# Count matrices of all 125 groups, most of them built in the first layer and kept in DRAM

## The diff under test

All 125 groups of the second layer now use count matrices, none is gathered. A group's 25 tiles are five chunks of five. During the first layer, chunks 0 to 3 of group g are built beside the first layer's own work on group g, and stored to DRAM (`stash`) by two DMAs per group. The second layer loads them in two halves, builds only chunk 4, and applies all. The iota that VectorE compares against moves from SBUF to PSUM (`iota_ps`), and ScalarE copies the edge features to PSUM (`edge_ps`) before VectorE adds the gathered rows. The first layer's adds, relus and sums are split in two pieces (16 and 9 tiles). Both final stages are written anew: the first keeps x on chip and leaves the second layer's r_in and x scaling to the end of that layer; the second turns 32 rows and not 96, since the sums of the count matrices are folded to one part already.

```diff
-    JG = 16
-    NG = 3 * J
-    NC = G - NG * JG // J
+    NC = G
+    CC, CS = C // 2, CH * SPAN
+    HB = J // CH - 1
+    BT, LT = HB * CH, CH
+    stash = [nc.dram_tensor(f"stash{k}", ((NC + 1) // 2, P, HB // 2, 2, 2, CC * CS), BF16, kind="Internal").ap() for k in range(2)]
-                V(ve.tensor_copy(iota_b[:, :], iota_i[:, :]))
+                V(ve.tensor_copy(iota_ps, iota_i[:, :]))
...
 layer_0, vector:
+                            def chunk(q):
+                                if not starts(g) or q >= HB:
+                                    return
+                                r = (slot * HB + q) % 2
...
+                                ve.tensor_tensor(b_hot[:, r, :, :], tiles_of(iota_ps, CH), last_dim(hi_g[:, slot, q * CH:(q + 1) * CH], P), ALU.is_equal)
+                                for t in range(CH):
+                                    last = ve.tensor_scalar(key_hot[:, r, t, :], key_iota, key_g[:, slot, q * CH + t:q * CH + t + 1], None, ALU.is_equal)
+                                last.then_inc(z_chunk, 1)
...
-                            ve.tensor_tensor(hi_hot[:, :, :], tiles_of(iota[:, :], J), last_dim(s_hi[:, :], P), ALU.is_equal).then_inc(s_v, 1)
+                                ve.tensor_tensor(hi_hot[:, :, :], tiles_of(iota_ps, J), last_dim(s_hi[:, :], P), ALU.is_equal).then_inc(z_hot, 1)
...
-                                ve.tensor_tensor(piece, piece, rows[:, slot, j0:j1, :], ALU.add).then_inc(s_v, 1)
+                                ve.tensor_tensor(edge_t[:, slot, 0:JA, :], edge_ps[:, 0:JA, :], rows[:, slot, 0:JA, :], ALU.add).then_inc(z_add, 1)
 layer_0, sync:
+                                for q in range(0, HB, 2):
+                                    sp.wait_ge(z_counts, g * BT + (q + 2) * CH)
+                                    sp.dma_start(stash[slot][bass.ds(use, 1), :, q // 2, :, :, :].squeeze(0).rearrange("p h q x -> p (h q x)"),
+                                                 stage[:, q // 2, :, :, :, :].rearrange("p h q c d -> p (h q c d)")).then_inc(z_stash[q // 2], 16)
 layer_0, scalar:
+                                sc.activation(edge_ps[:, 0:JA, :], edge_t[:, slot, 0:JA, :], ACT.Copy).then_inc(z_edge, 1)
...
+                                for t in range(BT):
+                                    if t % (2 * CH) == 0 and follows(g):
+                                        sc.wait_ge(z_stash[t // (2 * CH)], g * 16)
+                                    sc.wait_ge(z_built, g * BT + (t + 1))
+                                    sc.activation(stage[:, t // (2 * CH), :, t // CH % 2, :, t % CH * SPAN:(t % CH + 1) * SPAN],
+                                                  built[(slot * BT + t) % 2][:, :, 0:HK].rearrange("p h (c d) -> p h c d", d=SPAN), ACT.Copy).then_inc(z_counts, 1)
 layer_0, tensor:
+                                for t in range(BT):
...
+                                    for h in range(2):
+                                        last = te.matmul(built[(slot * BT + t) % 2][:, h, 0:HK], b_hot[:, r, t % CH, :],
+                                                         key_hot[:, r, t % CH, h * HK:(h + 1) * HK], start=True, stop=True)
+                                    last.then_inc(z_built, 1)
+                                    if t == 2 and follows(g):
+                                        ended()
+                                    if t == 3 * CH + 1:
+                                        counted_out()
 layer_1, sync:
-                            load_indices(sp, g, JG, src_t[:, slot, :], dst_t[:, slot, :], base_t[:, slot, :], l_in[slot])
+                            for h in range(2):
+                                sp.wait_ge(l_half, k * 2 + (h - 3))
+                                load_counts(sp, slot, use, h)
 layer_1, gpsimd:
-                            gathers(gp, 0, JG, table[:, :], rows[:, slot, :, :], src_t[:, slot, :], l_rows[slot])
 layer_1, tensor:
+                                if c0 in (0, CC):
+                                    te.wait_ge(l_load[other][c0 // CC], (use + slot) * 16)
+                                for c in range(c0, c1):
+                                    last = te.matmul(applied.rearrange("m (q d) -> m q d", d=CS), x_parts[:, c, :],
+                                                     counts[:, other, c // CC, :, c % CC, :], start=(c == 0), stop=(c == C - 1))
...
+                            apply(0, CC // 2)
+                            fold_slots()
+                            build(0)
+                            build(1)
+                            apply(CC // 2, CC)
+                            build(2)
+                            apply(CC, CC + CC // 2)
+                            build(3)
+                            build(4)
+                            put_slots()
+                            apply(CC + CC // 2, C)
```

More of the change, by code:

```diff
@@ L92, in build @@
         s_pe = sem("s_pe")
-        s_gp = sem("s_gp")
-        s_agg = sem("s_agg")
         s_out = sem("s_out")
+        z_stash = [sem(f"z_stash{r}") for r in range(HB // 2)]
+        l_load = [[sem(f"l_load{k}{h}") for h in range(2)] for k in range(2)]
         class Tally:
@@ L105, in __call__ @@
                 return self.n
[L107 removed]
+        V, A, PE = Tally(s_v), Tally(s_a), Tally(s_pe)
         def last_dim(ap, n):
@@ L170, in build, with load_counts, turns, starts @@
         n_const = V.n
+        def load_counts(sp, slot, use, h):
+            sp.dma_start(counts[:, slot, h, 0:HB, :, :].rearrange("p (r q) c d -> p r (q c d)", q=2),
+                         stash[slot][bass.ds(use, 1), :, :, h, :, :].squeeze(0).rearrange("p r q x -> p r (q x)")).then_inc(l_load[slot][h], 16)
         def layer_0():
-            turns = G // 2
-            def both(engine, step):
-                with engine.Fori(0, turns) as i:
-                    for slot in range(2):
-                        step(i, slot, i * 2 + slot)
-                step(turns, 0, G - 1)
+            pairs = (G - 2) // 2
+            def turns(engine, step):
+                step(0, 0, 0)
+                step(1, 1, 0)
+                with engine.Fori(0, pairs) as i:
+                    for slot in range(2):
+                        step(i * 2 + (2 + slot), slot, i + 1)
+                for g in range(2 + 2 * pairs, G + 1):
+                    step(g, g % 2, g // 2)
+            def starts(g):
+                return not isinstance(g, int) or g < G
+            def follows(g):
+                return not isinstance(g, int) or g > 0
             with ExitStack() as own:
@@ L228, in prepare_dve @@
                     ve.wait_ge(s_prep, 64)
[L229 to L233, removed]
+                    after(ve.tensor_copy(c_first[:, :], c_dst[:, :, 0]))
+                    V(ve.tensor_tensor(c_rel, c_dst, last_dim(c_first[:, :], P), ALU.subtract))
+                    after(ve.tensor_scalar(c_hi, c_src, 0.5 - C / 2, 1.0 / C, ALU.add, ALU.mult))
+                    after(ve.tensor_scalar(c_hi, c_hi, ROUND, ROUND, ALU.add, ALU.subtract))
+                    after(ve.scalar_tensor_tensor(c_key, c_hi, -float(C), c_src, ALU.mult, ALU.add))
+                    after(ve.scalar_tensor_tensor(c_key, c_key, float(SPAN), c_rel, ALU.mult, ALU.add))
                     n_keys = V.n
+                    V(ve.tensor_copy(base_f[:, :], first_0[:, :]))
+                    n_base = V.n
                     ve.wait_ge(s_const, 5)
@@ L329, in _, with step @@
                                      x[(P - 1) * C:N, :].rearrange("(p c) d -> p (c d)", p=1)).then_inc(s_x, 16)
-                        def refill(i, slot, g):
-                            sp.wait_ge(s_a, g + (len(ROUNDS) + 1))
-                            load(g + 2, slot)
-                        with sp.Fori(0, turns - 1) as i:
-                            for slot in range(2):
-                                refill(i, slot, i * 2 + slot)
-                        refill(turns - 1, 0, G - 3)
+                        def step(g, slot, use):
+                            other = 1 - slot
+                            if follows(g) and (not isinstance(g, int) or g + 1 < G):
+                                sp.wait_ge(z_msg, g * 2)
+                                load(g + 1, other)
+                            if starts(g):
+                                for q in range(0, HB, 2):
+                                    sp.wait_ge(z_counts, g * BT + (q + 2) * CH)
+                                    sp.dma_start(stash[slot][bass.ds(use, 1), :, q // 2, :, :, :].squeeze(0).rearrange("p h q x -> p (h q x)"),
+                                                 stage[:, q // 2, :, :, :, :].rearrange("p h q c d -> p (h q c d)")).then_inc(z_stash[q // 2], 16)
+                        turns(sp, step)
+                        for r in range(HB // 2):
+                            sp.wait_ge(z_stash[r], NC * 16)
                     @block.gpsimd
@@ L371, in _, with step, sums @@
                         prepare_pe(te)
```

(241 more changed lines are left out.)

645 lines of the change are left out of this document (312 added, 333 removed).

## What the kernel has to compute

```python
# layer 0
m = relu(x[src] + edge_attr);  neigh = segment_sum(m, dst)
x = layernorm(x + (1 + eps) * x + neigh)
# layer 1
out_deg, in_deg = clip(counts of src, 1), clip(counts of dst, 1)
agg = segment_sum((x * rsqrt(out_deg))[src], dst)
x = layernorm(x + agg * rsqrt(in_deg))
```

## Baseline

| | |
|---|---|
| time, median of 3 | 6591.69 us |
| profiled execution: its own time / its span | 6593.81 us / 6592.0 us |
| POOL (GpSimd) busy | 5096.6 us, 77% of the span |
| DVE (VectorE) busy | 2821.4 us, 43% |
| PE (TensorE) busy | 2728.0 us, 41% |
| ACT (ScalarE) busy | 1586.8 us, 24% |
| L133 gathers of the first layer | 3125 instructions, mean 1217 ns, 957.6 us idle before them |
| L133 gathers of the second layer | 1200 instructions, mean 1068 ns |
| L578 ACT, count matrix to bf16 | 1925 instructions, mean 984 ns |
| HBM read / written | 141.61 MB / 5.61 MB |

### One profiled run, no edit

How to read it: one execution, slowest core, us unless ns; L and a number is a source line. 1 busy time by engine, 2 the same in 40 slices (tenths; PEclk the granted TensorE clock), 3 DMA queues, 4 the chain that set the end, 5 groups by cost and what they waited for, 6 DMA issues and landing times. The chain is left out here.

```text
span 6592.0 us, 68332 instructions
## 1 busy us (share of the span) xinstructions
PE 2728.0 (41%) x22843; PEld 2281.8 (35%) x22843; DVE 2821.4 (43%) x4668; ACT 1586.8 (24%) x2158; POOL 5096.6 (77%) x4335
## 2 busy tenths in 40 slices
PE   2222222222222222222222222222358888888887
PEld 2222222222222222222222222222246666666765
DVE  5232232232232232232332332332367777777776
ACT  0000000000000000000000000000068888888886
POOL 7787787787787787787787787787767777777773
PEclk7565555555555555555655655655679999999998
DMA  1111111111111111111111111111011111111111
GB/s 45 24 22 21 24 21 21 24 21 22 24 21 22 24 21 22 24 21 22 24 21 22 24 21 22 24 21 22 18 38 19 19 19 18 18 19 19 18 19 28
DMA packets 246364, 147.86 MB, mean 22 GB/s; under 512 B 159962, under 2 KB 229163, under 8 KB 245803
## 3 DMA queue, kind: packets, MB, share of 16 engines
q0 software_dynamic: 138400, 80.97, 7.0%
q1 hardware_dynamic: 107940, 66.58, 4.1%
HBM read 141.61 MB, written 5.61 MB: 22 GB/s over the span
## 5 line engine op out<-in xcount | busy, mean ns | idle before, releaser
L133 POOL DMA_INDIRECT rows<-in_x,src_t x3125 | 3802.4, 1217 | 957.6 <-issue 952.0
L380 PE MATMUL agg<-dst_hot,msg 128*33 128x128 f32 x6250 | 934.7, 324 | 2503.2 <-ACT msg L364 2503.2
L380 PEld LDWEIGHTS agg<-dst_hot,msg 128*33 128x33 f32 x6250 | 827.8, 136 | 2603.6 <-ACT msg L364 2530.2
L133 POOL DMA_INDIRECT rows<-table,src x1200 | 1281.9, 1068 | 386.4 <-issue 379.5
L578 ACT ACTIVATE counts<-built 128x686 bf16<-128x686 f32 x1925 | 1451.3, 984 | 266.7 <-PE built L603 265.8
L364 ACT ACTIVATE msg<-edge_t 128x800 f32<-128x800 f32 (+1 forms) x126 | 108.9, 864 | 4609.4 <-DVE edge_t L297 4609.4
L297 DVE TENSOR_TENSOR edge_t<-edge_t,rows 128x800 f32<-128x800 f32 (+1 forms) x126 | 124.2, 986 | 2125.8 <-DMA rows<-in_x,src_t 2125.8
L603 PE MATMUL built<-key_hot,hi_hot 128*128 128x343 bf16 x3850 | 927.0, 324 | 104.2 <-ACT counts L578 57.2
L622 PE MATMUL applied<-counts,x_parts 128*96 128x175 bf16 x7546 | 911.1, 245 | 0.9 <-ACT prod L583 0.9
L622 PEld LDWEIGHTS applied<-counts,x_parts 128*96 128x96 bf16 x7546 | 784.1, 128 | 151.8 <-ACT counts L578 1.0
L376 PE MATMUL hist<-lo_hot,hi_hot 128*128 128x98 bf16 x3125 | 277.7, 283 | 1003.5 <-DVE lo_hot L288 1003.5
(11 more groups left out here) (109 smaller groups left out, 705.2 us busy)
## 6 DMA issues: line engine op xcount, KB each, us to landing
edge_t<-in_edge_attr SPq DMA_DIRECT2D x125, 400.0 KB
rows<-in_x,src_t POOLq DMA_INDIRECT x3125, 2.3
rows<-table,src POOLq DMA_INDIRECT x1200
src_t<-in_src SPq DMA_DIRECT2D x125, 12.5 KB
dst_t<-in_dst SPq DMA_DIRECT2D x125, 12.5 KB
base_t<-in_dst SPq DMA_DIRECT2D x125, 0.5 KB
x<-x SPq DMA_DIRECT2D x1, 1568.0 KB
x<-in_x SPq DMA_DIRECT2D x1, 1372.0 KB
```

Of the source, the lines that this page charges most:

```text
L133: gp.indirect_dma_start(rows_d[:, j, :], None, nodes, bass.IndirectOffsetOnAxis(ap=src_d[:, j:j + 1].bitcast(U32), axis=0),).then_inc(s, 16)
L380: last = te.matmul(agg[:, :], msg[:, j, :], dst_hot[:, j, :], start=(j == 0), stop=(j == J - 1))
```

## Timing with the edit

The kernel now needs 17.5% less time.

The kernel after takes 5438.9 us (median of 8 runs, 5436.6 to 5440.59 us) against 6591.26 us before (8 runs). The ratio is 0.8253, with a 95% interval of 0.8244 to 0.8262: 1152 us, or 17.5%, are gone. The profiled execution took 5439.97 us, with a span of 5438.2 us.

The account below looks back on a forecast made before the run. GpSimd's gathers were taken to bound the first layer, TensorE to need most of a second-layer group. First layer 4005, second layer 1500 and final stages 85 us sum to 5590 us, range 5430 to 5870 us.

Parts of the forecast that it names:

- First layer, what held the gathers up: First layer: gathers starting under a VectorE tensor_tensor with both inputs in SBUF wait; one PSUM input ends this, 38 to 31.8 us a group.
- First layer, its size: First layer: 125 groups of 31.8 us, 3975 us, plus about 30 us for longer preparation, against 4765 us; added work fits beside.
- Second layer, what paces it: Second layer: TensorE needs about 9.1 us of matmuls, about 11.3 us a group with fold, put and prod; loads need 8.6 us.
- the second layer's group: Second layer: 11.8 us a group, including 0.5 us for slower loads; 127 x 11.8 = 1500 us against 1720 us.
- The 0.5 us for the loads: Second layer: 0.5 us a group added in case sustained reads are slower than the rate giving 8.6 us for 3.5 MB.
- the two normalisations: The two final stages, one per layer: together about 85 us.
- What the move of the building is worth: Both layers: building fits beside the first layer's gathers; the second loses four fifths of the copies that paced it.
- The rival that would have made it slower: Both layers: PSUM input doesn't free GpSimd, added compares block it, loads sustain half the rate: 7400 us; chance of slower 0.08.
- the first leg: First layer: PSUM input doesn't free GpSimd and added compares block it too, about 41 us a group; alone near 6750 us.

## Afterwards

### Why the prediction was right

The forecast was 5590 us, in a range of 5430 to 5870 us; measured are 5438.9 us. The direction, the mechanisms and the range held, though the time lies only 9 us above the lower end: every term of the sum was too high, so that nothing cancelled, and little more would have put it outside. The main cause of the gain is in the first layer: gathers aren't held up any more by VectorE compares, since these read one of their two inputs from PSUM. This alone took 760 us off the kernel before; in the kernel after, the first layer is 788 us shorter and the second 339 us.

- **First layer, what held the gathers up.** Forecast: a gather that starts under a tensor_tensor with both inputs in SBUF waits for its end, and an input in PSUM ends this. This was shown both ways. The kernel before with nothing but this operand moved took 5827.9 us, 760 us less; the kernel after with this operand back in SBUF took 6576.9 us, 1138 us more. Between 2000 and 2600 us, gathers that started under one of the 3.5 us compares took 0.94 or 0.95 us with PSUM and 3.1 to 4.1 us without. The forecast had a held gather end some 0.7 us after the operation that held it; the rows that it read, and all other held gathers in that stretch, give 0.80 to 0.83 us, which changes no term of its sum. The Trainium skill has the rule in "SBUF — State Buffer", section "Who interferes with whom": VectorE with at most one input in SBUF and outside its two-port modes doesn't get in GpSimd's way, with two it does where GpSimd reads SBUF. The 0.94 us here agree with it. The same section goes on to infer, from a probe, that a tensor_tensor doesn't keep GpSimd from generating a DMA's descriptors; for these gathers the 3.1 to 4.1 us show otherwise.
- **First layer, its size.** Forecast: 31.8 us a group and 4005 us in all; the trace gives 31.5 us a group and 3978 us. The 20 matrices that are built, copied and stored per group beside it cost at most the 0.4 us by which 31.5 us exceed 25 undisturbed gathers (31.1 us), where 0.7 us were forecast: of the idle time before gathers all but 28 us in 980 is issue.
- **Second layer, what paces it.** Forecast: TensorE, with 9.1 us of matmuls and 2.2 us for the rest of its group (folding the three parts of the sums into one, putting them in their place, and waiting until ScalarE has copied the sums, `prod`), and the loads behind it, for whose unknown rate 0.5 us were added. TensorE does pace it: with 24 of 98 apply matmuls left out a group lost 1.9 us (79 ns each, 78 were forecast), and with half of the bytes loaded the time stayed at 5436 us. The rate of 410 GB/s from which the forecast had 8.6 us for a group's loads was seen in no run; the highest was 390 GB/s, 9.0 us, with the 24 matmuls left out and a DMA share of 0.99. So TensorE paces this layer with about 2 us a group to spare.
- **The term that was mis-sized** is the second layer's group: 11.8 us forecast, 10.9 us measured. The 0.5 us for the loads were not there (half of the bytes changed nothing), and fold, put and waits took about 1.8 us (10.9 less 9.1) where I had 2.2 us. That is 1500 us forecast against 1382 us, 118 of the 151 us by which the sum was too high. The others are the first layer, 27 us, and the two normalisations, 78 us against 85 us.
- **What the move of the building is worth.** The forecast treated it as free in the first layer and as the removal of ScalarE's copies from the second. The run without it gives its size: with the second layer building everything itself, a group is paced by 25 copies at 0.76 us and takes 19.45 us, and the kernel 6517 us. So the move saves 1078 us; without it, doing all groups by count matrices would have lost to the gathers that it replaces (some 690 us slower than the kernel before with only the PSUM operand). The 339 us that the second layer gained are the sum of these two: by the timelines it took 1721 us before, 2460 us when it built everything itself (739 us more), and 1382 us with the stored matrices (1078 us less).
- **The two parts depend on each other.** The moved compares are tensor_tensor operations as well. With the iota in SBUF they held the gathers up too, a group of the first layer took 40.9 us in place of 38.1 us before, and this ate nearly the whole gain of the second layer: the ratio was 0.9985.

The rival that would have made it slower, near 6750 us with gathers still held up under a PSUM operand and 7400 us with loads at half the rate as well, had neither leg: gathers run through such an operand, and the loads kept up even at 390 GB/s. Its price for the first leg was right, though: about 41 us a group if the compares go on blocking, and 40.9 us measured with the iota in SBUF.

### What to carry to other kernels

When GpSimd issues gathers back to back, look in the timeline for gathers that outlast a VectorE operation by the same time, here 0.8 us: they are held up by it, and putting one of its inputs in PSUM (here one constant of 128 columns) removes the wait without making any instruction shorter. Once a layer is bound by one engine, the idle engines there can do work of a later stage, even at the price of a round trip through DRAM (here 439 MB each way), but only if that work doesn't touch the bounding engine. Whether a busy engine or a busy DMA queue paces a loop is told by cutting the work of one and leaving the other, not by its share.

### What was not expected of the hardware

- The DMA share isn't linear in the rate, and a limit worked out from it was wrong. For the same transfers of 1715 KB it was 0.88 at 322 GB/s and, with 24 of 98 apply matmuls left out, 0.99 at 390 GB/s, while 322 / 0.884 would give no more than 364 GB/s. The Trainium skill gives about 436 GB/s for the 16 DMA engines into SBUF ("SBUF — State Buffer", section "SBUF: two separate sides"); the runs here stayed below it.
- TensorE ran at a granted clock of 1.00 (2.4 GHz) through the second layer of the kernel after, where PE is busy 95% of the time (1137.05 of 1200 us), against 0.95 in the second layer of the kernel before, where it is busy 86% of the time (1294.52 of 1500 us). It didn't matter in the first layer, where the clock was 0.73 and no gather waited for TensorE.
